# VectorE's late order: one low half of up ahead of the whole products, one low half of g ahead of chunk 2's first product

## The diff under test

Two low halves of VectorE's program are moved.

VectorE's program is reordered in two places. `up_lo_piece(6)` is called before `product(WHOLE)` and `product(WHOLE + 1)` where it was called behind them, and `g_lo(11)` is called before `product(12)` where it was called behind it. The instructions, their waits, their operands and all other engines' programs stay as they are.

```diff
@@ -1274,18 +1274,17 @@
             up_lo_piece(5)
             build(5)
             g_lo(THIRD)
+            up_lo_piece(6)
             product(WHOLE)
             product(WHOLE + 1)
-            up_lo_piece(6)
             product(LAST_CUT)
             up_lo_piece(7)
             g_lo(LAST_CUT)
             product(10)
             product(11)
-            for k in range(WHOLE, WHOLE + 3):
+            for k in range(WHOLE, WHOLE + 4):
                 g_lo(k)
             product(12)
-            g_lo(11)
             product(13)
             g_lo(12)
             build(6)
```

## What the kernel has to compute

```python
x = x + attention(layernorm(x))                 # chunked linear attention, not touched
h = layernorm(x)                                # (8, 512, 256)
# product-key experts: each token picks 4 heads x 8 of 4096 experts
w = einsum('btd,bthkd->bthk', h, down_embed[indices])
w = silu(w) * softmax(scores)
experts_states = einsum('bthk,bthkd->btd', w, up_embed[indices])
mlp = (silu(h @ Wg.T) * (h @ Wu.T)) @ Wd.T
x = x + mlp + experts_states
```

## Where the time went without the edit

| | us |
|---|---|
| time before, median of 3 (lowest to highest) | 187.78 (187.62 to 188.28) |
| the profiled execution, its own time | 187.68 |
| span of its slowest core (core 1) | 185.9 |
| spans of the 8 cores | 184.0, 185.9, 184.8, 184.4, 185.5, 185.7, 183.7, 185.4 |
| TensorE busy on core 1 | 169.0 (91%) |
| VectorE busy | 145.1 (78%) |
| ScalarE busy | 122.6 (66%) |

### One profiled run, no edit

How to read it: one execution, slowest core, us unless ns; L and a number is a source line. 1 busy time by engine, 2 the same in 40 slices (tenths; PEclk the granted TensorE clock), 3 DMA queues, 4 the chain that set the end, 5 groups by cost and what they waited for, 6 DMA issues and landing times.

```text
span 185.9 us, 3290 instructions; the slowest of 8 cores (183.7 to 185.9 us)
## 1 busy us (share of the span) xinstructions
PE 169.0 (91%) x1208; PEld 115.4 (62%) x1208; DVE 145.1 (78%) x370; ACT 122.6 (66%) x166; POOL 37.6 (20%) x25
## 2 busy tenths in 40 slices
PE   7399989799999999989889999797995999899994
PEld 2278876354444447634546864354994899898883
DVE  2765788689999989999638999897999979967101
ACT  3569568699999999989995878998092222422000
POOL 0130000000499898304040014500000000000000
PEclk9979999999999999999999999999999699999999
DMA  6999998069940011000310220202000010200000
GB/s 153 283 367 298 333 342 281 2 187 250 303 166 2 20 50 46 0 0 5 82 28 4 56 60 0 58 0 60 0 0 4 7 49 18 72 30 4 28 4 28
DMA packets 6209, 17.11 MB, mean 92 GB/s; under 512 B 1584, under 2 KB 2992, under 8 KB 4784
## 3 DMA queue, kind: packets, MB, share of 16 engines
q1 hardware_dynamic: 5904, 16.36, 28.8%
q10 hardware_dynamic: 288, 0.52, 1.2%
HBM read 13.73 MB, written 0.52 MB: 77 GB/s over the span
## 4 chain that ended last, share of the span: by engine, by line
PE 63%; ACT 18%; DVE 8%; issue 6%; DMA 4%; SPq 0%; DVEq 0%; ACTq 0%
PE psum L377 26%; PE psum L583 18%; PE psum L480 5%; ACT embs L619 5%; ACT zone L745 5%; PE psum L569 5%; DMA zone<-in_wwrite 4%; ACT late L659 3%; PE psum L425 2%; PE psum L391 2%; PE psum L448 2%; DVE late L1165 2%; ACT scaled L619 2%; PE psum L462 2%; DVE embs L318 1%
## 5 line engine op out<-in xcount | busy, mean ns | idle before, releaser
L377 PE MATMUL psum<-small,embs 128*128 128x512 f16 x192 | 43.7, 379 | 1.9 <-ACT zone L745 1.7
L583 PE MATMUL psum<-embs 128*128 128x256 f16 x320 | 42.0, 274 | 0.0
L583 PEld LDWEIGHTS psum<-embs 128*128 128x128 f16 x320 | 31.2, 98 | 3.6
L377 PEld LDWEIGHTS psum<-small,embs 128*128 128x128 f16 x192 | 18.2, 98 | 22.8 <-ACT zone L745 2.8
L1328 POOL TENSOR_TENSOR embs<-scaled,embs 128x1024 f16<-128x1024 f32 x8 | 18.2, 2271 | 35.4 <-ACT embs L619 27.9
L745 ACT ACTIVATE zone<-psum,small 128x512 f32<-128x512 f32 x32 | 21.2, 689 | 4.9 <-PE psum L377 4.9
L619 ACT ACTIVATE embs<-scaled 128x1024 f16<-128x1024 f32 x14 | 14.7, 1056 | 12.5 <-DVE scaled L1165 12.3
L619 ACT ACTIVATE embs<-late 128x512 f16<-128x512 f32 (+1 forms) x14 | 11.4, 813 | 16.3 <-DVE late L1165 11.5
L377 PE MATMUL psum<-small,late 128*128 128x512 f16 x96 | 20.9, 379 | 0.0
L569 PE MATMUL psum<-one_hot 128*128 128x128 f16 x256 | 18.0, 223 | 1.4 <-ACT late L619 0.9
L569 PEld LDWEIGHTS psum<-one_hot 128*128 128x128 f16 x256 | 17.1, 115 | 3.4 <-issue 1.3
(11 more groups left out here) (148 smaller groups left out, 271.5 us busy)
## 6 DMA issues: line engine op xcount, KB each, us to landing
embs<-in_down SPq DMA_DIRECT2D x4, 1024.0 KB, 19.5
embs<-in_up SPq DMA_DIRECT2D x4, 1024.0 KB, 11.8
one_hot<-small SPq DMA_DIRECT2D x32, 64.0 KB, 2.0
zone<-in_wg SPq DMA_DIRECT2D x1, 1024.0 KB, 7.6
zone<-in_wu SPq DMA_DIRECT2D x1, 1024.0 KB, 10.0
zone<-in_wd SPq DMA_DIRECT2D x1, 1024.0 KB, 13.0
zone<-in_wq SPq DMA_DIRECT2D x1, 512.0 KB, 5.4
late<-small SPq DMA_DIRECT2D x16, 32.0 KB, 1.9
```

The costliest lines, as they stand in the source:

```text
L377: last = pe.matmul(dst, stat(s, k), mov(m, k), start=(n == 0), stop=(n == 3 * ks - 1))
L583: last = pe.matmul(bank(UP_BANK[c % 2])[:, 0:D], g_s[:, c % 2, m, i, :], up_w(w, i), start=(i == 0 and (m, w) == HALVES[0]), stop=(i == NI ...
```

## On the chip

About level: a run takes 0.32% less time than it did.

Over 22 runs each, the changed kernel took 187.70 us in the median and the kernel before 188.14 us. The ratio is 0.9968, 95% interval 0.9954 to 0.9983: faster by 0.3%. That is 0.60 us by the ratio and 0.44 us by the medians, where 187.78 to 186.6, or 1.18 us, was forecast. The profiled execution took 187.66 us; its cores spanned 185.1, 184.3, 184.5, 184.0, 184.2, 183.2, 185.9 and 185.1 us.

What follows compares the result with a forecast made beforehand. VectorE was taken as the bound, its line 1.4 us earlier (1.20 plus about 0.2). That gave near 185.9 us without a clock fall, 186.7 to 187.8 with it on some cores; 186.6 us was taken, range 185.6 to 187.9.

Steps and rivals of the forecast that it cites:

- VectorE bounds the stretch, and the end moves with chunk 2's start: VectorE works without pause while TensorE waits 2.13 and 0.93 us; chunk 2's start, needing item 15's low half, sets the end.
- The low half of up fits in the pause ahead of the whole products: VectorE idles 1.36 us before the first whole product; the seventh low half of up, 1.20 us, fits there, saving 1.20 us.
- VectorE's line 1.4 us earlier: VectorE up to chunk 2: 1.20 us from the filled pause, about 0.2 us from product 13 no longer just behind its low half.
- TensorE's wait ahead of chunk 1 closes, and the one ahead of chunk 2 grows to about 1.9 us: Item 11's low half comes about 2.6 us earlier, closing chunk 1's 2.13 us wait; chunk 2's grows to about 1.9 us.
- The fall of the clock goes behind chunk 1 and may come up behind chunk 2, 1.6 us where it strikes: TensorE's clock fall should leave chunk 1; chunk 2's longer wait may call it up unhidden, about 1.6 us on cores hit.
- 186.6 us, a point 0.7 us above the time without the fall: Whole kernel: 186.6 us taken, between 185.9 us without the clock's fall and 186.7 to 187.8 us with it on some cores.
- with the fall: Case where TensorE's clock falls behind chunk 2's wait on some cores: whole kernel at 186.7 to 187.8 us.
- The time without the fall: Case where TensorE's clock does not fall behind chunk 2's wait: whole kernel near 185.9 us.

## Looking back

### Why the prediction was half right: the work moved as forecast, the clock's price was set too low

The main cause of the outcome: VectorE's shorter line was worth about 1.2 us, and between a third and a half of it was paid back, because the change moved TensorE's one long pause from ahead of chunk 1, where the slow clock behind it was partly hidden, to ahead of chunk 2, where nothing hides it. With TensorE kept busy through that pause by eight idle matmuls the changed kernel took 185.95 us, 0.9905 of the kernel before, instead of 0.9968.

- **VectorE bounds the stretch, and the end moves with chunk 2's start (right).** VectorE's chain set the starts of chunks 1 and 2, and behind chunk 2's start TensorE ran to the end without a pause. The last `finish` starts 23.0 to 23.1 us after chunk 2 on every core whose clock stays at 1.00 there, before and after.
- **The low half of up fits in the pause ahead of the whole products (right).** The pause went from 1.36 to 0.18 us.
- **VectorE's line 1.4 us earlier (0.2 us too much).** From the first whole product to chunk 2's start a core whose clock stays at 1.00 took 158.75 - 129.33 = 29.42 us before and 158.82 - 130.59 = 28.23 us after: 1.19 us saved. (The first whole product itself comes no later: it starts 7.0 us after the last z matmuls begin in both.) With only the low half of up moved it is 158.32 - 129.98 = 28.34 us, with only item 11's low half moved 158.57 - 129.26 = 29.31 us, so the parts give 1.08 and 0.11 us and add up. The forecast had 1.20 and 0.2 us. What it left out, by the rows of VectorE: a low half starts about 0.15 us after the product ahead of it, while a product that stands right behind another starts 0.25 us after it, and each of the two moves makes one such pair.
- **TensorE's wait ahead of chunk 1 closes, and the one ahead of chunk 2 grows to about 1.9 us (right).** The first went from 2.13 us to nothing, the second from 0.93 to 2.00 us.
- **The fall of the clock goes behind chunk 1 and may come up behind chunk 2, 1.6 us where it strikes (the mechanism right).** It came up on five of eight cores and cost 1.64 us there: the first 24 matmuls took 4.44 us instead of 2.78 us.
- **186.6 us, a point 0.7 us above the time without the fall (this step failed).** The forecast had 185.9 us without the fall and 186.7 to 187.8 us with it on some cores, and took a point between the two cases, as if the chip as a whole could be in either. That puts the fall at 0.7 us. It cost 1.64 us on a core that had it and 0.63%, about 1.2 us, of the kernel's time, as filling the pause shows. The time is that of the slowest of eight cores. The profiled execution shows the fall on five of them, so some core has it in nearly every execution, and the slowest is as a rule one of those. The runs agree: in the three kernels with a pause of 2 us or more (the one before, the changed one, the one with item 11's low half moved alone) the slowest core had lost clock somewhere (a mean of 0.991 or less) in all of 41 runs; in the three without (the first two with the pause filled, and the one with the low half of up moved alone) it had a mean of 0.998 or more in at least 11 of 19. That mean does not say where the clock was lost, so this step is borne out, not traced run by run. The forecast's own case "with the fall" was the one to count on.
- **The time without the fall (right, in part by luck).** The forecast's 185.9 us was 0.990 of the kernel before, and with the pause filled 0.9905 was measured, though VectorE's share in it was 0.2 us too large.
- **The sum as it should have stood.** VectorE's line gives -1.19 us. Before, the fall lay behind chunk 1's wait: a core that had it took 160.20 - 129.58 = 30.62 us to chunk 2's start, against 29.42 us without it. That is 1.20 us; the rest was hidden, as the wait ahead of chunk 2 shrank from 0.93 to 0.48 us. After the change the fall costs 1.64 us. So -1.19 + 0.44 = -0.75 us between two cores that have the fall; 0.60 us was measured by the ratio. Whether the last 0.15 us is one more core with the fall, or the spread of the cores' starts, stays open.
- **The clock-free worth of the change.** With the long pause filled in both kernels, the changed one took 185.95 us and the one before 187.26 us; 0.9905 / 0.9972 = 0.993, about 1.3 us, which is VectorE's 1.19 us come through. The fall cost 0.28% before and 0.63% after.
- **Which part does what.** The low half of up moved alone gave 185.97 us, ratio 0.9901: it leaves TensorE's idle time in two waits of 1.04 and 0.94 us, and no core's clock falls. Item 11's low half moved alone gave 188.69 us, ratio 1.0039: it leaves 0.71 us ahead of chunk 1 and 2.25 us ahead of chunk 2, and five cores' clocks fall.

The rows from which the two spans to chunk 2's start are taken, of the kernel before on core 3 and core 1, then of the changed kernel on core 2 (its chunk 2 starts at 158.82, core 3's before at 158.75, and core 1's first whole product at 129.58):

```profile
129.33 2.71 DVE L1165 SCALAR_TENSOR_TENSOR scaled<-psum,small,zone 128x1024 f32<-128x1024 f32 x2 [1.37 <-issue]
...
160.20 0.27 PE L583 MATMUL psum<-scaled,embs 128*128 128x256 f16 x1 [0.48 <-ACT embs L619]
...
130.59 2.71 DVE L1165 SCALAR_TENSOR_TENSOR scaled<-psum,small,zone 128x1024 f32<-128x1024 f32 x2
```

That the clock can drop to about half, and on some cores only, is what the granted clock in the windows shows: a 2 us window lying wholly in the fall reads 0.50 on core 5 of the changed kernel, and cores 2, 4 and 7 read 1.00 over 157 to 163 us. By the Trainium skill, "TensorE: Matmul & The Clock Gate", section "Part 1: The HAM clock gate (the "warmup" mystery)", the array runs at 1.2 or 2.4 GHz according to how busy it has been of late, and the watch over it runs freely, not from the kernel's start. The trace agrees on the two levels, 0.50 and 1.00 of full speed. That the same 2.00 us pause struck cores 0, 1, 3, 5 and 6 and spared 2, 4 and 7 fits the free-running watch; no run here tests it by itself.

### What to carry to other kernels

When an engine that feeds TensorE is the bound, an earlier start for one stretch of TensorE's work saves nothing by itself: it gathers the idle time at the next wait. Look at how long the longest pause becomes and what stands behind it, and leave the idle time in short pieces, or where slack follows it. When the time is that of the slowest of several cores, reckon with the worse case once it is likely on any one core, not with the mean of the cases; and where a long pause can't be avoided, idle matmuls that end before the data is there cost nothing here and kept the clock up.

### What the runs showed of the hardware that was not expected

Pauses of 1.99 to 2.26 us ahead of a dense stretch were followed by a fall of the clock on 14 of 24 cores (four in the kernel before, five in the changed one, five with item 11's low half moved alone). With only the low half of up moved each of the 8 cores has three pauses of 0.93 to 1.07 us, and none of them was followed by a fall. A difference of 1 us in the length of one pause was so worth up to 1.6 us at the end. These are single profiled executions of each kernel; lengths between 1.07 and 1.99 us were not tried.
